# Two additions on GpSimd taken apart, and one copy moved on ScalarE, in a top-k attention layer

### What does this kernel compute?

```python
scores = jnp.einsum('bhid,bhjd->bhij', q, k) * SCALE
rel_k = rel_k_emb[dist]
scores = scores + jnp.einsum('bhid,ijd->bhij', q, rel_k)
top_vals = jax.lax.top_k(scores, TOPK)[0]          # TOPK = 64 of 256
threshold = top_vals[..., -1:]
scores = jnp.where(scores < threshold, -jnp.inf, scores)
attn = jax.nn.softmax(scores, axis=-1)
```

### What does the change do?

GpSimd makes in an odd slot only the addition of the even head of the next pair. The addition of the odd head follows at the first point of the next, even slot, after `scale(h)`, `negate(h + 1)` and `mix` of the slot before, and ahead of `low` in that slot. In the last slot of a turn both additions stay together. ScalarE copies the two score tiles of the next pair after the exponential of the even head and before that of the odd head; before, they came after both.

```diff
@@ GpSimd: in `for p in range(4 * h, 4 * h + 4)`, under `if h % 2 and p == 4 * h + 2` @@
                                     scale(h - 1)
                                 for j in n.makes(h):
                                     rel_add(2 * j)
+                                if h == H1 - 1:
+                                    for j in n.makes(h):
+                                        rel_add(2 * j + 1)
+                            if h % 2 == 0 and p == 4 * h:
+                                for j in n.makes(h - 1):
                                     rel_add(2 * j + 1)
@@ ScalarE: in the loop over slots @@
                         if now is not None and h % 2:
                             exp1(h - 1)
-                            exp1(h)
                         for j in n.makes(h):
                             if h % 2 == 0:
                                 qk_out(j)
...
                             if h % 2:
                                 scores_leave(2 * j)
                                 scores_leave(2 * j + 1)
+                        if now is not None and h % 2:
+                            exp1(h)
```

### What did one profiled run look like?

The page is one execution under the profiler, slowest core; times in us unless marked ns, Lnnn a source line. Parts: engine busy times, 40 slices in busy tenths (PEclk is TensorE's granted clock), DMA queues, the critical chain, the costliest instruction groups (busy, mean ns, idle before and its releaser), DMA issues. The chain is left out here.

```text
span 3795.1 us, 65967 instructions
## 1 busy us (share of the span) xinstructions
PE 2923.5 (77%) x18104; PEld 1932.9 (51%) x18104; DVE 3458.8 (91%) x14013; ACT 1882.1 (50%) x6025; POOL 1965.2 (52%) x3174
## 2 busy tenths in 40 slices
PE   2668878778887888787787878887888878865676
PEld 2445555555555555555555555555555545543323
DVE  6699999999999999999999999999999999999212
ACT  1345555555555555555564555555555645543100
POOL 1336565655655565656565565556565555554100
PEclk9688989898988888888988898898888898887667
DMA  6022223232322222232223222232223222234399
GB/s 199 37 87 89 84 84 95 80 94 76 95 84 81 90 90 90 81 95 79 94 80 93 81 89 83 88 97 76 93 79 95 81 89 81 87 120 137 116 389 318
DMA packets 362023, 396.18 MB, mean 104 GB/s; under 512 B 88851, under 2 KB 350518, under 8 KB 359734
## 3 DMA queue, kind: packets, MB, share of 16 engines
q1 hardware_dynamic: 357046, 387.78, 32.1%
q10 hardware_dynamic: 4608, 4.20, 0.3%
HBM read 202.62 MB, written 189.27 MB: 103 GB/s over the span
## 5 line engine op out<-in xcount | busy, mean ns | idle before, releaser
L1751 DVE MAX8 top<-shared 128x8 f32<-128x256 f32 x3456 | 1286.1, 412 | 0.0
L1759 DVE MATCH_REPLACE8 shared<-top,shared 128x256 f32<-128x256 f32 x3072 | 1232.6, 409 | 0.0
L1387 ACT ACTIVATE shared<-bank 128x512 f32<-128x512 f32 (+2 forms) x800 | 382.1, 486 | 460.5 <-PE bank L1285 174.5
L1315 PE MATMUL bank<-shared 128*64 128x256 f32 x3072 | 497.2, 452 | 57.3 <-ACT shared L1387 48.8
L992 POOL TENSOR_SCALAR shared<-shared,rsum 128x256 f32<-128x256 f32 x512 | 239.8, 481 | 575.8 <-DVE rsum L1773 550.5
L974 POOL TENSOR_SCALAR shared<-scores,top 128x256 f32<-128x256 f32 x256 | 293.4, 1146 | 293.6 <-DVE top L1749 280.8
L984 POOL TENSOR_SCALAR spare<-spare,rsum 128x128 f32<-128x128 f32 (+1 forms) x512 | 227.8, 464 | 236.1 <-DVE rsum L1653 236.1
L1315 PEld LDWEIGHTS bank<-shared 128*64 128x64 f32 x3072 | 217.2, 156 | 257.0 <-issue 146.5
L966 POOL TENSOR_TENSOR scores<-scores,rel_in 128x512 f32<-128x512 f32 x256 | 323.1, 1284 | 16.2 <-ACT scores L1387 14.4
L1273 PE MATMUL bank<-xnT,wqk 128*128 128x256 f32 x1024 | 305.1, 451 | 26.1 <-ACT xnT L1387 26.1
L1528 ACT ACTIVATE shared<-scores,nmax 128x256 f32<-128x256 f32 x512 | 241.3, 497 | 84.5 <-POOL nmax L946 76.7
(11 more groups left out here) (213 smaller groups left out, 6718.6 us busy)
## 6 DMA issues: line engine op xcount, KB each, us to landing
rel_scr<-rel_sb SPq DMA_DIRECT2D x256, 383.0 KB, 2.5
rel_in<-rel_scr SPq DMA_DIRECT2D x256, 256.0 KB, 3.0
att_scr<-shared SPq DMA_DIRECT2D x256, 256.0 KB, 2.1
shared<-att_scr SPq DMA_DIRECT2D x256, 127.0 KB, 2.2
spare<-in_w SPq DMA_DIRECT2D x18, 1024.0 KB, 13.8
w<-in_w SPq DMA_DIRECT2D x18, 1024.0 KB, 12.7
fc<-in_w SPq DMA_DIRECT2D x14, 1024.0 KB, 13.0
wqk<-in_w SPq DMA_DIRECT2D x7, 1024.0 KB, 14.0
```

The costliest lines, as they stand in the source:

```text
L1315: ins = pe.matmul(outs[i], v, probsT1[:, i, kc, :], start=(kc == 0), stop=(k > 0 and kc == NT - 1))
L1387: act.activation(dst, src, ACT.Copy, **kw).then_inc(done, 1)
L1751: last[t] = ch.step(dve.max(top[:, h % 2, t, r, :], src))
L1759: last[t] = ch.step(dve.match_replace(work[:, t, :], top[:, h % 2, t, r, :], src, NEG))
```

### How long did it take before?

| | before |
|---|---|
| median time | 3799.58 us |
| time of the profiled execution | 3797.17 us |
| its span in the trace | 3795.1 us |
| TensorE busy (matmul) | 2923.5 us, 77% |
| VectorE busy | 3458.8 us, 91% |
| ScalarE busy | 1882.1 us, 50% |
| GpSimd busy | 1965.2 us, 52% |
| mean granted TensorE clock | 0.855 of full speed |

### Faster or slower?

The kernel now needs 2.7% less time.

The kernel after takes 3697.15 us (median of 4 runs, 3693.89 to 3700.51) beside 3798.43 us of the kernel before, a ratio of 0.9731 with a 95% interval of 0.9715 to 0.9748: 101.3 us less.

A forecast was written before the change was run, and what follows sets the result against it. The prediction took VectorE to bound the attention turns. Removing most of the select's collision was to save 112 x 0.95 = 106 us, less 5 us for late pairs and waits, giving 3698 us, range 3672 to 3735 us.

The forecast's parts named there:

- VectorE sets the pace, so its microseconds come off the end: Attention turns: VectorE busy at 90% or more, longest wait row 14.9 us; a microsecond taken there should come off the end.
- The select is held by a collision with GpSimd's addition, not by data: Odd head's select: a VectorE instruction with two large operands collides with GpSimd's addition; excess about 136 us over 256 executions.
- About 1.0 us goes in a typical pair: Odd head's first select instruction: with one addition left ending near 1920.55, about 1.0 us of its 1.57 us goes.
- The sum: Selects, 7 pairs in each of 16 turns: 112 x 0.95 = 106 us gained, less 5 us.
- one late pair: Odd slots: in about one pair in seven GpSimd reaches the first addition late and part of the collision stays.
- The 5 us taken off: Deduction from the 106 us for pairs where GpSimd comes late and for some microseconds returning as waits.
- Beside MAX8 and MATCH_REPLACE8 the moved addition costs nothing: Second addition's new place: MAX8 and MATCH_REPLACE8 expected not to feel it; the MAX8 pair keeps 0.74 us inside the additions.
- ScalarE's half is worth nothing by itself: ScalarE's copies, 1.06 us: the delayed odd exponential would end near 1915.3, 5 us ahead of the select, so no gain alone.
- The way to a slower kernel, by a later `low`: Later addition delays `low` and TensorE by up to 1.28 us per pair; about 3822 us; slower by over 0.2%: chance 0.03.

### Why was the prediction right, and where a term was off?

The main cause of the 101.3 us: in an odd slot GpSimd's second addition of relative scores (1.27 us) ran exactly while VectorE's select needed to read its two tiles, and held the first select instruction until it had ended. With the addition elsewhere, the selects' total fell from 250.4 to 149.9 us, and the time from 3798.43 to 3697.15 us.

- **VectorE sets the pace, so its microseconds come off the end.** Right. VectorE's busy time fell by 100.6 us, the span by 96.6 us, and the stretch from the first to the last select by 98.8 us. The step named waits of 14.9 us as the longest row inside the turns; at the starts of the 16 turns VectorE waits another 15.4 us in all. That changes little: from the first to the last select VectorE was idle for 38 us in all, and after the change for 40 us.
- **The select is held by a collision with GpSimd's addition, not by data.** Right, and shown. With a foreign addition that shares no tile with the select put in the old place, the kernel took 3781.4 us; with a one-input instruction of 0.78 us there, 3748.9 us; with a memset of 0.74 us there, 3696.0 us. The forecast spoke of an addition; the runs showed that each of the tried GpSimd instructions that read SBUF does it, with one operand too. The forecast also spoke of a VectorE instruction with two large operands; a VectorE addition with one tile in SBUF and one in PSUM took its usual 0.68 us beside a GpSimd addition, so two large operands alone are not enough.
- **About 1.0 us goes in a typical pair.** Right, slightly small: 1.09 us in slots 1, 3, 9, 11 and 13, from 1.98 to 0.89 us. The lines of the kernel before already gave 1.57 - 0.48 = 1.09 us.
- **The sum: 0.95 us for each of 112 pairs is 106 us, less 5 us for late pairs and waits.** This is the step that was off. It took seven pairs of a turn as nearly alike, with one late pair in which part of the collision stays. There are five alike. In slot 5 GpSimd comes late, as forecast, and 0.54 us goes. In slot 7 VectorE itself comes late: it has work of the first attention directly ahead of the select, so most of the second addition was over before it and the pair took only 1.26 us; 0.30 us goes. The sum is 16 x (5 x 1.09 + 0.54 + 0.30) = 101 us, or 0.90 us for each of 112. The 80 typical pairs gave 0.14 us each above the 0.95 us of the sum, 11 us in all, and the overlooked slot 7 gave 0.65 us less in each of 16 turns, 10 us in all. That these two cancelled is luck; that the forecast came within 1 us of the measured 3697.15 us rests on it. The 5 us taken off were about what slot 5 cost by itself, 16 x (0.95 - 0.54) = 7 us.
- **Beside MAX8 and MATCH_REPLACE8 the moved addition costs nothing.** Right: MAX8 kept its mean of 412 ns. One addition more in that place, 112 in all and 110.3 us of GpSimd time, left the time at 3699.1 us. The Trainium skill's page SBUF — State Buffer, section Who interferes with whom, says that a DVE instruction with at most one SBUF input, outside the 2-port modes, does not contend with GpSimd, and this trace agrees.
- **ScalarE's half is worth nothing by itself.** Right: alone it gave 3797.97 us, ratio 0.9992 (0.9983 to 1.0001), while GpSimd's half alone gave 3693.3 us, the whole gain.
- **The way to a slower kernel, by a later `low`.** It did not happen. VectorE's wait for TensorE's scores of the first attention went from 14.9 to 18.2 us in total, and even with `low` pushed back by another 1.04 us in each pair the time did not move beyond its uncertainty.

What is left of the collision is 149.9 - 128 x 0.89 = 36 us: about 17 us in slot 15, where both additions stay together, about 18 us in slot 5 and 1 us in slot 7.

### What carries over to other kernels?

Where VectorE sets the pace, look at the spread of each of its instructions: a select of 0.47 us at the least and 1.6 us at the most, with a VectorE that shows no wait, pointed here to GpSimd, and the timeline of the two engines side by side names the instruction. A VectorE instruction with two tiles in SBUF wants no reading GpSimd instruction beside it, so GpSimd's work belongs where VectorE runs instructions with at most one tile in SBUF; in this kernel 110 us more of it there were free. When such a gain is sized, take every slot of the loop by itself: one in which either engine comes late has a different share.

### What did the runs show of the hardware?

- The hold lasts to the end of the GpSimd instruction and is not a slowdown in proportion. The select instruction ends 0.28 us after a holding addition, 0.28 us after a foreign one and 0.27 us after a one-input instruction, whether that took 1.27, 1.05 or 0.78 us. The hold is booked as busy time of VectorE and appears in no wait.
- Which of two instructions goes first is not read from their recorded starts alone. In the typical slot before, the select starts at 1920.50 while the first addition still runs for 0.07 us, and the second addition, right behind it, goes ahead of it. In slot 5 the select had been held for 0.9 us when the first addition ended, and went ahead of the second. The timeline of the kernel before, slot 5:

```profile
1950.19 2.68 POOL L966 TENSOR_TENSOR scores<-scores,rel_in 128x512 f32<-128x512 f32 x2
...
1950.54 1.20 DVE L1780 SCALAR_TENSOR_TENSOR shared<-scores,top,shared 128x256 f32<-128x256 f32 x1
...
1951.68 1.47 DVE L1780 SCALAR_TENSOR_TENSOR shared<-scores,top,shared 128x256 f32<-128x256 f32 x1
```

  The first select instruction ends at 1951.74, between the two additions, which together take 2.68 us and not 2.49 as elsewhere; the second instruction is then held by the second addition. After the change the same slot has 1.20 and 0.93 us, the second held by the addition's successor on GpSimd, which works on the gates and reads SBUF too:

```profile
1905.62 1.27 POOL L966 TENSOR_TENSOR scores<-scores,rel_in 128x512 f32<-128x512 f32 x1
...
1905.97 1.20 DVE L1786 SCALAR_TENSOR_TENSOR shared<-scores,top,shared 128x256 f32<-128x256 f32 x1
...
1906.85 0.90 POOL L915 TENSOR_TENSOR shared<-shared 32x256 f32<-32x256 f32 x1
...
1907.10 0.93 DVE L1786 SCALAR_TENSOR_TENSOR shared<-scores,top,shared 128x256 f32<-128x256 f32 x1
```

- What decides this order was not isolated. A memset of 0.74 us ahead of that gates instruction let the second select instruction through in 0.47 us, and slot 5 fell from 2.07 to 1.59 us.
- GpSimd's addition of 128x512 took 1.27 us with two different tiles, the result written over one of them, and 1.04 us with one tile as both inputs and the result elsewhere. A TENSOR_SCALAR of 128x704 took 0.78 us, less than 2.75 times the 0.48 us of 128x256. Why was not tested.
